# Score products of two heads on the two halves of the array, with three score banks and one bank for the sums over states

**Profile.** The page is one execution under the profiler, slowest core; times in us unless marked ns, Lnnn a source line. Parts: engine busy times, 40 slices in busy tenths (PEclk is TensorE's granted clock), DMA queues, the critical chain, the costliest instruction groups (busy, mean ns, idle before and its releaser), DMA issues. The chain is left out here.

```text
span 1781.6 us, 25105 instructions
## 1 busy us (share of the span) xinstructions
PE 1459.3 (82%) x8187; PEld 1120.9 (63%) x8187; DVE 1228.8 (69%) x1496; ACT 812.7 (46%) x1998; POOL 211.1 (12%) x68
## 2 busy tenths in 40 slices
PE   3366566888989889889988899888988999988995
PEld 2112243657666667767666776667675777788885
DVE  0399888798869776876869775975878775523230
ACT  1322413544555445544555454544564454435551
POOL 0000030013010320113010210113011201030000
PEclk9867767888999999888999999997999999999996
DMA  3031334444452561634362552544363545334222
GB/s 63 20 135 58 112 88 118 91 109 123 95 107 78 127 148 36 138 86 129 85 122 88 141 113 54 132 110 104 78 126 97 130 95 88 69 82 74 44 47 46
DMA packets 242735, 168.71 MB, mean 95 GB/s; under 512 B 175280, under 2 KB 212384, under 8 KB 242592
## 3 DMA queue, kind: packets, MB, share of 16 engines
q1 hardware_dynamic: 76192, 124.97, 23.0%
q10 hardware_dynamic: 166400, 41.95, 17.6%
HBM read 120.21 MB, written 46.68 MB: 94 GB/s over the span
## 5 line engine op out<-in xcount | busy, mean ns | idle before, releaser
L1095 DVE TENSOR_REDUCE nmax<-S 128x2 f32<-128x512 f32 x256 | 175.6, 686 | 299.7 <-PE S L587 299.6
L512 PE MATMUL Y<-bx,cst 128*128 128x512 f32 x512 | 287.4, 690 | 47.5 <-DVE bx L992 47.5
L610 PEld LDWEIGHTS O<-v,PTs 128*128 128x128 f32 x2048 | 279.1, 198 | 64.5 <-issue 53.6
L587 PE MATMUL S<-hT,qs 128*128 128x256 f32 x1024 | 294.2, 414 | 25.1 <-DVE qs L1090 24.0
L985 DVE TENSOR_TENSOR_SCAN bx<-dA,bx 128x1024 f32<-128x1024 f32 x128 | 296.6, 2318 | 13.2
L808 ACT ACTIVATE Pm<-S,nmax 128x256 f32<-128x256 f32 x512 | 236.6, 470 | 106.8 <-DVE nmax L1095 90.0
L610 PE MATMUL O<-v,PTs 128*128 128x64 f32 x2048 | 265.3, 274 | 0.0
L725 ACT ACTIVATE dA<-dt,a_neg 128x510 f32<-128x510 f32 x256 | 169.9, 716 | 152.8 <-DVE bx L985 99.2
L587 PEld LDWEIGHTS S<-hT,qs 128*128 128x128 f32 x1024 | 191.8, 208 | 50.0 <-DVE qs L1090 29.4
L512 PEld LDWEIGHTS Y<-bx,cst 128*128 128x128 f32 x512 | 111.7, 224 | 177.2 <-issue 124.0
L596 PE MATMUL PT<-cst,Pm 128*128 128x128 f32 x1024 | 171.0, 293 | 62.1 <-ACT PTs L815 59.3
(11 more groups left out here) (121 smaller groups left out, 1425.7 us busy)
## 6 DMA issues: line engine op xcount, KB each, us to landing
Bb<-bc_rows SPq DMA_DIRECT2D x64, 512.0 KB, 4.5
Cb<-bc_rows SPq DMA_DIRECT2D x64, 512.0 KB, 5.6
mixed_rows<-V SPq DMA_DIRECT2D x64, 256.0 KB, 2.2
v<-mixed_rows ACTq DMA_DIRECT2D x64, 256.0 KB, 6.4
attn_rows<-attn SPq DMA_DIRECT2D x64, 256.0 KB, 2.5
A2b<-attn_rows ACTq DMA_DIRECT2D x64, 256.0 KB, 6.5
proj_rows<-V SPq DMA_DIRECT2D x32, 256.0 KB, 2.1
P<-proj_rows ACTq DMA_DIRECT2D x32, 256.0 KB, 6.4
```

The costliest lines, as they stand in the source:

```text
L512: last = nc.tensor.matmul(Y[m][:, :], ident, bx[:, c % 3, j, :], start=(c < 2 and j == 0), stop=(c >= NCH - 2 and j == 1))
L587: last = nc.tensor.matmul(S[i % 2][:, it * L:(it + 1) * L], qs[:, i // 2 % 2, i % 2, it * P:(it + 1) * P], hT2[:, s * L:(s + 1) * L], star ...
L610: last = nc.tensor.matmul(O[:, o:o + DH], PTs[:, i % 2, jt, it * P:(it + 1) * P], v[:, s, jt * H + h, :], start=(jt == 0), stop=(jt == 1))
L1095: nc.vector.tensor_reduce(nmax[:, i % 2, :], S[i % 2][:, :].rearrange("p (i j) -> p i j", i=2), AX.X, ALU.max, negate=True).then_inc(s_mx. ...
```

**Starting point.**

| | before |
|---|---|
| median of 3 runs | 1776.49 us (1770.61 to 1781.92) |
| the profiled execution: time / span | 1783.36 us / 1781.6 us |
| TensorE matmuls (PE) busy | 1459.3 us, 82% of the span |
| TensorE weight loads (PEld) busy | 1120.9 us, 63% |
| VectorE (DVE) busy | 1228.8 us, 69% |
| ScalarE (ACT) busy | 812.7 us, 46% |
| GpSimd (POOL) busy | 211.1 us, 12% |
| mean granted TensorE clock | 0.896 of full speed |
| DMA | 168.71 MB, mean 95 GB/s |

**Computes.**

```python
def step(h, inp):
    dA_t, dBx_t, C_t = inp
    h = dA_t * h + dBx_t
    y = jnp.einsum('bdn,bn->bd', h, C_t)
    return (h, y)
...
q = jnp.einsum('btc,hdc->bhtd', x, Wq)
k = jnp.einsum('btc,hdc->bhtd', x, Wk)
...
scores = jnp.einsum('bhid,bhjd->bhij', q * scale, k)
probs = jax.nn.softmax(scores, axis=-1)
attn = jnp.einsum('bhij,bhjd->bihd', probs, v)
```

**Change tried.** Q and K are now projected apart, two heads at a time: the weights of heads 2a and 2a+1 stand side by side, so that one matmul gives Q of both heads on partitions 0 to 63 and 64 to 127, and a second one gives K. A score product then contracts over 64 rows only; the products of the two heads alternate between the upper and the lower half of the array. The scores of a pair of heads are formed together in every second slot and go to three banks in turn. The projection of the next pair but one stands right behind them, and its copy out of PSUM moves from VectorE to ScalarE. The third score bank is one of the two `Y` banks: the chunks of the recurrence now go through the first half of the channels and then the second, the first half's sums are added to `y` by a new step ("half") and the one bank is used again. The B and C rows are therefore loaded for each chunk, 16 loads of B and 16 of C per pair of sequences in place of 8 and 8, into two buffers each as before. In the set-up the product of the weights is replaced by transposes. Left out of the diff: the views of the staged weights, the counts of four semaphores, and the order in which the weights are loaded.

```diff
--- before.py
+++ after.py
...
         bdt = sb("bdt", [P, HALF])
         a_neg = sb("a_neg", [P, HALF, NS])
         d_skip = sb("d_skip", [P, HALF])
-        m_qk = sb("m_qk", [P, H, DM])
+        wq_t = sb("wq_t", [P, H // 2, P])
+        wk_t = sb("wk_t", [P, H // 2, P])
         wv_t = sb("wv_t", [P, NE * DH])
         wg_t = sb("wg_t", [P, 2, NE, H])
         wo_t = sb("wo_t", [DH, NE, DM])
...
         def bank(name):
             return ctx.enter_context(nc.psum_tensor(name, [P, 512], F32))
-        Y = [bank("Y0"), bank("Y1")]
-        S = [bank("S0"), bank("S1")]
+        Y = bank("Y")
+        S = [bank("S0"), bank("S1"), bank("S2")]
         Q, PT, O, X = bank("Q"), bank("PT"), bank("O"), bank("X")
...
             plan(t, ("M1", "chunk", c), vector=t + 1.5)
             plan(t + 2.5, ("M1", "times_c", c))
             plan(t + 4.5 if c < NCH - 1 else 31.0, ("M1", "sum", c))
+        plan(19.5, ("M1", "half"))
         for e in ENGINES:
             PLAN[e].sort(key=lambda entry: entry[0])
...
                     sp.wait_ge(s_xds.sem, s_xds.at(k, 1))
                     sp.dma_start(bc_dram[k], xdbl[RK:RK + 2 * NS, :]).then_inc(s_bcw.sem, 16)
                 elif (stage, name) == ("M1", "chunk"):
-                    if a[0] % 2 == 0:
-                        g = a[0] // 2
-                        rows = bc_dram[k, 2 * g:2 * g + 2, :]
-                        if g == 0:
-
-                            sp.wait_ge(s_dtx.sem, s_dtx.at(k, 1))
-                        else:
-                            sp.wait_ge(s_bm.sem, s_bm.at(k, 2 * (g - 1)))
-                        sp.dma_start(Bb[:, g % 2], grow(rows, 0, P)).then_inc(s_bb[g % 2].sem, 16)
-                        rows = bc_dram[k, NS + 2 * g:NS + 2 * g + 2, :]
-                        sp.wait_ge(s_cm.sem, s_cm.at(k, 2 * (g - 1)))
-                        sp.dma_start(Cb[:, g % 2], grow(rows, 0, P)).then_inc(s_cb[g % 2].sem, 16)
+                    c = a[0]
+                    g = c % (NCH // 2)
+                    rows = bc_dram[k, 2 * g:2 * g + 2, :]
+                    if c == 0:
+
+                        sp.wait_ge(s_dtx.sem, s_dtx.at(k, 1))
+                    else:
+                        sp.wait_ge(s_bm.sem, s_bm.at(k, c - 1))
+                    sp.dma_start(Bb[:, c % 2], grow(rows, 0, P)).then_inc(s_bb[c % 2].sem, 16)
+                    rows = bc_dram[k, NS + 2 * g:NS + 2 * g + 2, :]
+                    sp.wait_ge(s_cm.sem, s_cm.at(k, c - 1))
+                    sp.dma_start(Cb[:, c % 2], grow(rows, 0, P)).then_inc(s_cb[c % 2].sem, 16)
                 elif (stage, name) == ("M2", "gate"):
                     if isinstance(k, int) and k == 0:
                         sp.wait_ge(su_pool.sem, su_pool.at(0, 16))
...
             for i in range(4):
                 pe.wait_ge(su_act.sem, su_act.at(0, 5 + i))
+                stage, a0 = (wq_stage, wk_stage)[i // 2], 4 * (i % 2)
                 for j in range(4):
-                    last = nc.tensor.matmul(X[:, j * P:(j + 1) * P], wq_stage[:, 4 * i + j, :], wk_stage[:, 4 * i + j, :],
-                                            start=True, stop=True)
+                    last = nc.tensor.transpose(X[:, j * P:(j + 1) * P], stage[:, a0 + j, :], ident)
                 last.then_inc(su_pe.sem, 1)
             pe.wait_ge(su_dve.sem, su_dve.at(0, 1))
...
                     nc.tensor.matmul(X[:, :], w_dt[:, m * P:(m + 1) * P], xdbl[0:RK, :], start=True, stop=True).then_inc(s_zt.sem, 1)
                 elif (stage, name) == ("M1", "sum"):
                     c = a[0]
-                    m = c % 2
-                    if c < 2:
-                        pe.wait_ge(s_y1.sem, s_y1.at(k, m - 1))
+                    m, g = divmod(c, NCH // 2)
+                    if g == 0:
+                        pe.wait_ge(s_y1.sem, s_y1.at(k, m))
                     pe.wait_ge(s_cm.sem, s_cm.at(k, c + 1))
                     for j in range(2):
-                        last = nc.tensor.matmul(Y[m][:, :], ident, bx[:, c % 3, j, :], start=(c < 2 and j == 0),
-                                                stop=(c >= NCH - 2 and j == 1))
+                        last = nc.tensor.matmul(Y[:, :], ident, bx[:, c % 3, j, :], start=(g == 0 and j == 0),
+                                                stop=(g == NCH // 2 - 1 and j == 1))
                     last.then_inc(s_nr.sem, 1)
                 elif (stage, name) == ("M2", "project"):
                     fill(b, s_t1, lag, 1)
...
             def project_q(k, n):
-                s, h = divmod(2 * n, H)
+                s, a = divmod(n, H // 2)
                 if n == 0:
                     pe.wait_ge(s_hT2.sem, s_hT2.at(k, 1))
                 pe.wait_ge(s_qs.sem, s_qs.at(k, n))
-                for j in range(2):
-                    last = nc.tensor.matmul(Q[:, j * L:(j + 1) * L], m_qk[:, h + j, :], hT2[:, s * L:(s + 1) * L],
+                for j, w in enumerate((wq_t, wk_t)):
+                    last = nc.tensor.matmul(Q[:, j * L:(j + 1) * L], w[:, a, :], hT2[:, s * L:(s + 1) * L],
                                             start=True, stop=True)
                 last.then_inc(s_q.sem, 1)
-            def scores(k, i):
-                s = i // H
-                pe.wait_ge(s_qs.sem, s_qs.at(k, i // 2 + 1))
-                pe.wait_ge(s_ex.sem, s_ex.at(k, i - 1))
+            def scores(k, n):
+
+                pe.wait_ge(s_qs.sem, s_qs.at(k, n + 1))
+                pe.wait_ge(s_ex.sem, s_ex.at(k, 2 * n - 1 if n else 0))
                 for it in range(2):
-                    last = nc.tensor.matmul(S[i % 2][:, it * L:(it + 1) * L], qs[:, i // 2 % 2, i % 2, it * P:(it + 1) * P],
-                                            hT2[:, s * L:(s + 1) * L], start=True, stop=True)
-                last.then_inc(s_sc.sem, 1)
+                    for e in range(2):
+                        rows = slice(e * DH, (e + 1) * DH)
+                        last = nc.tensor.matmul(S[(2 * n + e) % 3][:, it * L:(it + 1) * L], qs[rows, n % 2, 0, it * P:(it + 1) * P],
+                                                qs[rows, n % 2, 1, :], start=True, stop=True)
+                        if it:
+                            last.then_inc(s_sc.sem, 1)
             def turn_probs(k, i):
                 pe.wait_ge(s_ex.sem, s_ex.at(k, i + 1))
...
                 for i in range(SLOTS):
                     if heads:
                         turn_probs(k, i)
-                        if i + 2 < SLOTS:
-                            scores(k, i + 2)
+                        if i % 2 == 0 and i + 2 < SLOTS:
+                            scores(k, i // 2 + 1)
+                        if i % 2 == 0 and i + 4 < SLOTS:
+                            project_q(k, i // 2 + 2)
                     if follow and i == SLOTS - 1:
                         scores(k + 1, 0)
+                    if follow and i >= SLOTS - 2:
+                        project_q(k + 1, i - (SLOTS - 2))
                     for stage, *a in steps("tensor", i):
                         if has(stage, b):
                             step(b, stage, *a)
                     if heads:
                         if i:
                             attend(k, i - 1)
-                        if i % 2 == 0 and i + 4 < SLOTS:
-                            project_q(k, i // 2 + 2)
-                    if follow and i >= SLOTS - 2:
-                        project_q(k + 1, i - (SLOTS - 2))
                     for stage, *a in steps("tensor", i + 0.5):
                         if has(stage, b):
                             step(b, stage, *a)
-                if follow:
-                    scores(k + 1, 1)
                 if heads:
                     attend(k, SLOTS - 1)
                 s, lag, j = freed[0]
...
                     .then_inc(su_act.sem, 1)
             for i in range(4):
                 act.wait_ge(su_pe.sem, su_pe.at(0, 6 + i))
-                nc.scalar.activation(m_qk[:, 4 * i:4 * i + 4, :].rearrange("p e f -> p (e f)"), X[:, :], ACT.Copy,
-                                     scale=float(DH) ** -0.5).then_inc(su_act.sem, 1)
+                w, a0 = (wq_t, wk_t)[i // 2], 4 * (i % 2)
+                nc.scalar.activation(w[:, a0:a0 + 4, :].rearrange("p a f -> p (a f)"), X[:, :], ACT.Copy,
+                                     scale=(float(DH) ** -0.5, 1.0)[i // 2]).then_inc(su_act.sem, 1)
             act.wait_ge(su_pe.sem, su_pe.at(0, 10))
             nc.scalar.activation(mod_t[:, :, :].rearrange("p a n -> p (a n)"), X[:, 0:4 * NSEQ], ACT.Copy).then_inc(su_act.sem, 1)
             act.wait_ge(su_pe.sem, su_pe.at(0, 11))
...
                     nc.scalar.activation(flat, flat, ACT.Ln, bias=one).then_inc(s_lz.sem, 1)
                 elif (stage, name) == ("M1", "chunk"):
                     c = a[0]
-                    g, m = divmod(c, 2)
+                    m, g = divmod(c, NCH // 2)
                     if c == 0:
                         act.wait_ge(s_dt.sem, s_dt.at(k, 1))
```

(55 more changed lines are left out.)

**Effect.** The edit cost 2.7% of the run time.

The changed kernel takes 1828.05 us (median of 4 runs, 1825.91 to 1835.48), the kernel before 1779.2 us in the same comparison: a ratio of 1.0266, with a 95% interval of 1.0218 to 1.0314. It is slower by 2.7%, and lies above the forecast range. The profiled execution of the changed kernel has a span of 1833.7 us.

What follows compares the result with a forecast made beforehand. TensorE was taken to bound the kernel: 70% of about 110 us saved on the scores reaches the end, 1776 - 77 = about 1700 us, set at 1705 us for small waits; range 1635 to 1790 us, 8 times in 10.

Steps and rivals of the forecast that it cites:

- TensorE sets the pace, so 70% of the work saved reaches the end.: Steady part: TensorE matmuls busy 140 and 144 of 160 us; of 110 us saved, 77 us reach the end.
- The overlap on the two halves of the array.: Scores, 294.2 us of matmuls: passes overlap only where one product's last meets the next one's first, saving about 110 us.
- 3 of 8 passes hidden: Scores: of the 8 passes of four products 3 are hidden, about 110 us; fully side by side 147 us.
- The projection keeps its count and size.: Projection matmuls on TensorE: count and size stay the same; no time was given for them.
- The doubled loads as the way to the slower side.: B and C loads, 128 more of 512 KB, arrive late and halves don't overlap: about 1865 us; slower by over 1%, chance 0.15.
- 0.7 us per chunk: Slower case: VectorE waits 0.7 us on each of 128 chunks for late B and C loads.
- ScalarE can bear the copies.: ScalarE, busy 80 us of 160 in the steady part, takes 128 copies of about 602 ns, 77 us, and can bear them.

Runs made afterwards that it cites:

- state part alone: Kernel before with one bank of state sums, channel halves in turn, the new adding step and B and C loaded per chunk; scores, projection, copies as before: 1791.57 us.
- the kernel with the evened slots: Changed kernel with the projection of the next pair of heads and its copy on ScalarE one slot later, in the odd slots: 1768.45 us, ratio 0.9936.

**Why the prediction was wrong.**

**The main cause** of the 2.7% is TensorE's order of work: the change put the scores of both heads of a pair into the even slots, where the projection of the next pair stood already, and left the odd slots with too little to cover what they wait for. TensorE's idle time in the odd slots grew from 10.2 to 19.2 us per pair of sequences, 9.0 of the 11.0 us that its idle time grew by in all. With the projection and its copy moved one slot on, into the odd slots, and nothing else changed, the kernel took 1768.45 us in place of 1828.05 us, and the odd slots idled for 9.6 us. With only the copy moved it took 1821.05 us. So some 53 of the 60 us belong to TensorE's order. The other way round: with the change's state part alone the kernel took 1791.57 us, and with the paired heads added and the projection and its copy left in their old places 1817.22 us.

One spot shows how it comes about, and that a second effect joins in. TensorE mixes the values of two blocks (`X<-P,bd`), GpSimd then makes the next masks `bd`, and the next mix needs them. TensorE and GpSimd in that stretch, in the kernel before (start us, us):

```profile
995.22 1.89 PE L547 MATMUL X<-P,bd 128*128 128x64 f32 x16
...
996.95 0.60 PE L596 MATMUL PT<-cst,Pm 128*128 128x128 f32 x4
...
997.20 3.67 POOL L1144 TENSOR_TENSOR bd<-mixT,cst 128x2048 f32<-128x2048 f32 x1 [14.79 <-PE X L547]
...
997.39 1.03 PE L587 MATMUL S<-hT,qs 128*128 128x256 f32 x4
...
998.26 1.88 PE L512 MATMUL Y<-bx,cst 128*128 128x512 f32 x4
...
999.98 1.00 PE L610 MATMUL O<-v,PTs 128*128 128x64 f32 x8
...
1001.01 1.97 PE L547 MATMUL X<-P,bd 128*128 128x64 f32 x16
```

and in the changed kernel, from the scores of two heads in the slot ahead on:

```profile
1007.36 1.13 PE L592 MATMUL S<-qs 64*128 64x256 f32 x8
...
1008.43 0.70 PE L581 MATMUL Q<-hT,wq_t 128*128 128x256 f32 x2
...
1010.23 1.95 PE L550 MATMUL X<-P,bd 128*128 128x64 f32 x16
...
1012.02 0.60 PE L602 MATMUL PT<-cst,Pm 128*128 128x128 f32 x4
1012.19 2.29 DVE L1001 TENSOR_TENSOR_SCAN bx<-dA,bx 128x1024 f32<-128x1024 f32 x1
...
1012.26 5.67 POOL L1153 TENSOR_TENSOR bd<-mixT,cst 128x2048 f32<-128x2048 f32 x1 [18.34 <-PE X L550]
...
1012.46 1.88 PE L515 MATMUL Y<-bx,cst 128*128 128x512 f32 x4
...
1014.18 1.00 PE L616 MATMUL O<-v,PTs 128*128 128x64 f32 x8
...
1018.08 3.65 PE L550 MATMUL X<-P,bd 128*128 128x64 f32 x16 [2.90 <-POOL bd L1153]
...
1022.51 2.08 PE L592 MATMUL S<-qs 64*128 64x256 f32 x8
```

Before, the scores of one head stood in this odd slot, and TensorE came back to the next mix 3.9 us after the last one, just as the masks (3.67 us) were done. In the changed kernel it was through after 3.0 us, the masks took 5.67 us, and TensorE waited 2.90 us. Only 0.9 us of this wait is the missing scores; the other 2.0 us are the longer mask product, which fell just behind the start of a scan of the recurrence on VectorE (1012.19 us). It takes 5.6 to 5.7 us at this spot in all five periods, and 3.67 us in the kernel before. And TensorE paid again: the granted clock was 1.00 (2.4 GHz) from 1005 to 1015 us and 0.50 (1.2 GHz) from 1018 to 1026 us, right behind that wait, so the mix took 3.65 us in place of 1.95 us and the scores 2.08 us in place of 1.13 us. With the projection in this slot TensorE was through after 3.9 us, the masks took 4.21 us, the wait was 0.57 us and the clock, 1.00 from 988 to 1006 us, did not fall:

```profile
995.53 4.21 POOL L1153 TENSOR_TENSOR bd<-mixT,cst 128x2048 f32<-128x2048 f32 x1 [19.83 <-PE X L550]
...
995.73 0.60 PE L581 MATMUL Q<-hT,wq_t 128*128 128x256 f32 x2
...
996.31 5.57 DVE L1001 TENSOR_TENSOR_SCAN bx<-dA,bx 128x1024 f32<-128x1024 f32 x1
...
999.88 1.97 PE L550 MATMUL X<-P,bd 128*128 128x64 f32 x16 [0.57 <-POOL bd L1153]
```

The longer masks are not the main cause: with the projection and its copy in their old places the mask product took 4198 ns in the mean, less than the 4240 ns of the kernel with the evened slots, and TensorE still waited 51.8 us for the masks in all, against 30.4 us.

The Trainium skill, "TensorE: Matmul & The Clock Gate", section "HAM oscillation", describes a kernel in which waits between groups of matmuls throttle the array, so that the next group starts slow; the trace agrees, 0.50 right after 2.90 us of idle.

Point by point:

- **"TensorE sets the pace, so 70% of the work saved reaches the end."** This step failed. The forecast was 1705 us (1635 to 1790 us): the paired scores free 110 us of TensorE's time, and 77 us of them reach the end. Work was saved, 9.4 us of 159.8 us per pair of sequences at full clock, and none of it reached the end: TensorE's idle time grew by 11.0 us, and the low clock, for which the forecast had no term, took 5.4 us more. TensorE was busy for 82% of the span, but here the work of a slot also covers what the next product waits for, and the work taken out of the odd slots came back as waits there. The saved work was also less than the 110 us of the forecast: roughly 75 us in all (8 x 9.4). Even with the slots evened out only about 10 us of it came through.
- **The overlap on the two halves of the array.** I expected 3 of 8 passes hidden. The trace shows the passes of the two halves in pairs, each pair starting within some 6 ns, so that 4 of 8 are hidden: the 8 passes of four products take 1.13 to 1.14 us where the 4 passes of one head took 1.03 us before. But entering and leaving the half array cost time: from the scores to the product behind them it is 1.07 us (1007.36 to 1008.43) against 0.87 us for one head before (997.39 to 998.26), and that product is longer as well (next point). The Trainium skill, "TensorE: Matmul & The Clock Gate", Part 3, states that matmuls on different row groups run side by side; the trace agrees. In busy time the scores lost 117.6 us, near the 110 us forecast: more passes were hidden than expected, and part of the gain went into these changes.
- **"The projection keeps its count and size."** True, but behind a product on half the array it costs more: the first product of the projection took 10.0 us per pair of sequences at full clock, 7.3 us once it no longer followed the scores, when the products that then stood there took 1.8 us more instead. In the lines above it is 0.70 us against 0.60 us. The projection's matmuls, over five such periods (one per pair of sequences), went from 89.25 to 102.01 us, the low clock included. The Trainium skill, "TensorEngine Tiling (Array Packing)", Key Properties, says that a change of tiling mode drains TensorE. The trace agrees: it shows 0.17 us of idle weight load ahead of the scores and 0.33 us behind them. No run took the changes of mode away, so their price stands by the trace alone.
- **The doubled loads as the way to the slower side.** The side was right, the reason mostly not. The loads with the new order of the chunks, put on the kernel before alone, cost 0.7%; leaving half of them out of the changed kernel gave 3 us (1824.71 us), and out of the kernel with the evened slots 13 us (1755.8 us, likely but not certain). What they do is delay a store in the same queue: the projected values land in 3.8 us at the median in place of 2.1 us, ScalarE issues their fetch only behind that, and TensorE waits for its copy (59.3 us before and 93.2 us in the changed kernel, 81.9 us with half of the loads). VectorE waited only 6.7 us in all for `Bb`, not 0.7 us per chunk.
- **"ScalarE can bear the copies."** Right in the main. It waited 153.7 us for the projection at the copy, and moving only the copy away from that wait gave 7 us.

GpSimd's mask product grew from 4051 to 4434 ns in the mean. The loads are not the reason: it was 4388 ns with half of them and 3996 ns with the state part alone. The traces show what it goes with. In 254 of the 256 mask products of the eight traces (before, changed, and the six runs) it takes 3.67 us, plus what is left at its start of the operation that VectorE has under way less 0.18 us, to within 0.12 us; VectorE's row maxima and its copies of `qs` don't count. So it took 5.67 us behind a scan of 2.29 us that had just begun. VectorE waits in its turn: a scan that began while the masks were being made took 5.57 us in place of 2.29 us. No run moved this overlap alone.

Open is how the 53 us divide among waits that less work leaves bare, longer masks and the low clock, and which wait keeps the saved work from reaching the end in the kernel with the evened slots, where the even slots idle for 19.8 us per pair of sequences in place of 14.3 us.

**What to carry to other kernels.**

In a pipeline by slots, look at the work that each slot has to cover, not at the busy share of the engine: a product made twice as fast and moved into every second slot empties the others, and each wait there may bring the clock down as well. When pairing two units of work, put the other movable work, here the projection, into the slot that the pairing empties; with its copy, that one move was worth 60 of 1828 us here. Before blaming added DMA traffic, leave half of it out: here that gave 3 us as long as the main cause stood, and some 13 us once it was gone.

**What the runs showed of the hardware.**

Score products on the upper and the lower 64 rows of the array ran side by side in float32, although each is made of two passes on the same rows: four products took 1.13 us, where two with all 128 rows took 1.03 us. Up to the start of the product behind them it was 1.07 us against 0.87 us, and that product, on the whole array again, took 0.70 us in place of 0.60 us.

A store of 256 KB behind two loads of 512 KB in the same queue landed in about 4 us at the median in place of 2.1 us, while the loads took 4.7 to 4.8 us, against 4.5 and 5.6 us before.

GpSimd's product of two operands in SBUF (128x2048, float32) took 3.67 us when no operation of VectorE on SBUF data was under way at its start, and 5.67 us when it began 0.07 us behind the start of a scan of 2.29 us on VectorE; a scan that began 0.8 us into such a product took 5.57 us.
